# Stack blocks of 16 rows put on every sixth partition instead of 16 neighbouring ones

### What does this kernel compute?

```python
gate = einsum('bshd,bnhd->bhsn', q, km)          # km: mean key of a block of 32
vals, idx = top_k(gate, 4)                       # future blocks out, own block always in
scores = einsum('bihd,bjhd->bhij', q, k) * d ** -0.5
p = softmax(where(mask, scores, NEG))
o = einsum('bhij,bjhd->bihd', p, v)              # then a norm per head and Wo
g = silu(x @ w_gate) * (x @ w_up)                # 8 experts of 176, all computed,
out = einsum('teh,ehd,te->td', g, w_down, comb) + shared
```

### What was edited?

A block takes partitions `block, block + 6, ..., block + 90` instead of `16 * block` to `16 * block + 15`, in QS and KS alike, so that the matmul contracts the same 96 pairs in another order. Bias rows, constants and maxima stay on partitions 96 to 114, and the source of each DMA is the same.

```diff
                     for block, (of_q, of_k) in enumerate(BLOCKS):
-                        rows = slice(block * DH, (block + 1) * DH)
+                        rows = slice(block, R_BIAS, len(BLOCKS))
                         if which == 0:
                             sp.dma_start(QS[rows, b, :, :], src[of_q]).then_inc(q_stacked[b], 16)
                         else:
                             sp.dma_start(KS[rows, b, :, :], src[of_k]).then_inc(k_stacked[b], 16)
```

### What did one profiled run look like?

The page is one execution under the profiler, slowest core; times in us unless marked ns, Lnnn a source line. Parts: engine busy times, 40 slices in busy tenths (PEclk is TensorE's granted clock), DMA queues, the critical chain, the costliest instruction groups (busy, mean ns, idle before and its releaser), DMA issues. The chain is left out here.

```text
span 422.3 us, 6068 instructions
## 1 busy us (share of the span) xinstructions
PE 344.9 (82%) x2028; PEld 239.7 (57%) x2028; DVE 301.1 (71%) x857; ACT 170.7 (40%) x305; POOL 175.2 (41%) x121
## 2 busy tenths in 40 slices
PE   0796866649779989999999999999673988996981
PEld 0584654536546756676666666666562775443741
DVE  3867499857997877894554755674759859568694
ACT  1422742641224323235454444544203667747510
POOL 7663462562545633554255735575455000000023
PEclk9999889696999999999999999999985889899798
DMA  8700279999998311112111141110008000000011
GB/s 280 103 2 1 85 136 186 138 161 170 186 142 137 73 47 53 62 37 64 60 37 39 40 137 39 39 37 2 1 2 262 1 2 0 0 1 0 2 50 50
DMA packets 23605, 30.20 MB, mean 72 GB/s; under 512 B 3496, under 2 KB 19024, under 8 KB 23568
## 3 DMA queue, kind: packets, MB, share of 16 engines
q1 hardware_dynamic: 19542, 18.80, 24.3%
q10 hardware_dynamic: 4032, 11.01, 8.6%
HBM read 24.99 MB, written 4.82 MB: 71 GB/s over the span
## 5 line engine op out<-in xcount | busy, mean ns | idle before, releaser
L388 POOL TENSOR_TENSOR wl<-wr,wh 128x768 fp32r<-128x768 f32 x28 | 51.4, 1835 | 68.8 <-ACT wh L474 52.9
L530 ACT ACTIVATE PT<-bank 128x512 f32<-128x512 f32 (+1 forms) x88 | 44.3, 557 | 38.1 <-PE bank L953 38.0
L687 DVE TENSOR_REDUCE mx<-bank 128x1 f32<-128x384 f32 (+3 forms) x88 | 52.2, 636 | 8.4 <-PE bank L935 8.2
L150 PE MATMUL bank<-xh,wh 128*128 128x512 f32 x112 | 50.3, 449 | 4.4 <-DVE gb L812 1.4
L426 POOL TENSOR_TENSOR gl<-gb,gh 128x512 fp32r<-128x512 f32 x28 | 36.5, 1303 | 36.3 <-DVE gh L819 23.7
L152 PE MATMUL bank<-xh,wl 128*128 128x512 f32 x112 | 45.4, 406 | 0.0
L151 PE MATMUL bank<-xl,wh 128*128 128x512 f32 x112 | 45.3, 404 | 0.0
L934 PE MATMUL bank<-KS,QS 112*128 112x128 bf16 (+3 forms) x128 | 33.5, 313 | 14.1 <-DVE mx L687 7.4
L1214 POOL TENSOR_TENSOR left<-xn,x 128x256 f32<-128x256 f32 x8 | 7.0, 897 | 87.6 <-DVE xn L1441 87.6
L150 PE MATMUL bank<-wh,gh 128*128 128x256 f32 x112 | 37.3, 333 | 0.5 <-POOL gl L426 0.5
L537 ACT ACTIVATE th<-bank 128x512 f32<-128x512 f32 x28 | 16.7, 596 | 46.0 <-PE bank L152 45.9
(11 more groups left out here) (235 smaller groups left out, 832.3 us busy)
## 6 DMA issues: line engine op xcount, KB each, us to landing
wr<-in_w_chunks_dram ACTq DMA_DIRECT2D x28, 384.0 KB, 3.2
QS<-parts_dram SPq DMA_DIRECT2D x12, 256.0 KB
KS<-parts_dram SPq DMA_DIRECT2D x12, 256.0 KB, 9.3
parts_dram<-wp SPq DMA_DIRECT2D x12, 128.0 KB, 3.4
parts_dram<-x SPq DMA_DIRECT2D x12, 128.0 KB, 12.8
w_ai<-in_w_ai_dram SPq DMA_DIRECT2D x1, 1152.0 KB, 6.1
x<-in_x_dram SPq DMA_DIRECT2D x2, 512.0 KB, 6.3
KS<-in_x_dram SPq DMA_DIRECT2D x1, 1024.0 KB, 5.3
```

The source lines that it names most:

```text
L150: pe.matmul(out, l_hi, r_hi, start=start, stop=False, skip_group_check=skip)
L388: pool.tensor_tensor(wl[:, s % 3, :, :], wr[:, s % 2, :, :], wh[:, s % 3, :, :].bitcast(F32), ALU.subtract).then_inc(wl_ready, 1)
L530: act.activation(PT[:, k % 8, 0:n], bank[k % 2][:, 0:n], ACT.Exp, scale=float(DH) ** -0.5).then_inc(P_ready, 1)
L687: dve.tensor_reduce(mx[:, b * TB + i, heads[0]:heads[-1] + 1], bank[k % 2][:, 0:len(heads) * n].rearrange("p (h n) -> p h n", n=n), AX.X, ...
```

### How long did it take before?

| | us |
|---|---|
| median of 3 runs | 426.17 (425.14 to 426.6) |
| profiled execution | 424.12 |
| its span | 422.3 |
| PE / DVE / ACT / POOL busy in the span | 344.9 / 301.1 / 170.7 / 175.2 |
| queue of SyncE and queue of ScalarE, share of 16 DMA engines | 24.3% / 8.6% |

### Did it help?

New time over old: 0.9925, so faster.

The changed kernel takes 422.81 us (median of 6 runs, 422.2 to 424.21) against 426.28 us before (median of 6, 425.14 to 426.86). The ratio is 0.9925, with a 95% interval of 0.9906 to 0.9945: 3.5 us faster, where 5.6 us was forecast. The wait that the change was to take away is gone; more than half of what it won was lost again within 40 us.

What follows compares the result with a forecast made beforehand. The prediction took the kernel, where the change acts, as bound by its transfer queue, then VectorE. 5.1 us of wait plus 0.5 us of clock made 5.6 us, giving 420.6 us, range 416.5 to 424.5 us.

Steps and rivals of the forecast that it cites:

- the few neighbouring partitions limit the stacks, not the number of pieces: Stack loads: 104 to 143 GB/s, set by the few neighbouring partitions written; rows six apart should lift it.
- the stretch that the forecast named: Between 61.6 and 71.2 us, where stack loads were said to move at 104 to 143 GB/s.
- the whole wait goes: Before batch 0's first scores: at 1.5 times the load rate the wait goes entirely, 5.1 us of the gain.
- the slack: SyncE's queue: key stack done by 76 us, before the bias store; bias rows there at 87.5 us, TensorE at 90.3.
- the key stack done by 76 us: At 1.5 times the rate each stack takes 9 us instead of about 13, ending the key stack before the bias store.
- VectorE then sets the pace: After the wait goes, VectorE is the limit: 7.42 of 8 us and 9.85 of 10 us busy.
- TensorE's half clock costs nothing more: TensorE's lower clock at 97 to 105 us (0.70): only VectorE's free 0.58 us can come back, no loss counted.
- The sum: Gain of 5.1 us from the wait plus 0.5 us from the clock, 5.6 us, with later work moving up by it.

### Why was the prediction right, and which step of it failed?

The main cause of the gain is one wait. Before, TensorE stood for 5.38 us ahead of the first scores, and VectorE for 5.10 us, until the block-bias rows of batch 0 came; they stood behind that batch's key stack in SyncE's queue. Scattered rows let the stacks through faster, the queue was empty when the bias rows were ready, and the wait went: from the issue of the query stack to the first row maxima the kernel took 35.14 us instead of 41.03. With the fast stacks kept and the queue filled up with five more loads the wait was 5.16 us again, that stretch took 40.11 us, and the kernel took 426.36 us, against 426.52 for the kernel before (ratio 0.9997, 0.9971 to 1.0022). With the rows of batch 0 alone scattered it took 420.93 us, with those of batch 1 alone 425.29 us, against 425.65 us for the kernel before in that call.

- **That the few neighbouring partitions limit the stacks, not the number of pieces, was right.** The pieces stayed at 1 KB and as many, and the traffic rose from 104 to 143 GB/s to 200 to 243. (In the stretch that the forecast named it was 106 to 143, up to 70.4 us; the 104 is from the key stack.) It need not take rows far apart: on every second partition of 32 the stacks ran at about 183 to 228 GB/s.
- **That the whole wait goes was right; the slack was overrated.** The forecast had the key stack done by 76 us, with 1.5 times the old rate. Its own rows don't give 76: before, the key stack was issued at 75.54 us, a query stack 4 us shorter brings that to about 71 us, and with 9 us for the load it ends at about 80. The rate rose by about 1.8; the key stack was issued at 71.89 us, since it still waits for the levels of k, and its traffic ended between 81 and 82 us. The bias store was issued at 82.45 us: in time by about 1 us, not by 5.
- **That VectorE then sets the pace, so that TensorE's half clock costs nothing more, failed.** The sum counted 0.5 us as coming back from the clock and nothing as lost to it. In the trace after, 3.12 us were lost between the first maxima and the bias store of batch 1 (39.83 us instead of 36.71). Before, TensorE came out of its wait at half clock and needed all of the 8 us from 97 to 105 us, so it had no hole while VectorE worked on the block choice of batch 1. After, it came in at full clock, finished early and stood for 3.30 and 2.06 us waiting for VectorE. The granted clock was 1.2 GHz from 97.0 to 103.8 us, from within the first hole on, and from 110.6 to 114.1 us, just behind the second. Then VectorE waited in turn, through ScalarE, for TensorE's slower expert matmuls (1.59 us at once), and was busy for 6.10 of 8 us instead of 7.42. With both holes filled by matmuls whose results nobody uses, the clock stayed at 2.4 GHz, VectorE was busy for 7.91 of 8 us, the stretch took 36.96 us, and the kernel took 419.58 us, 6.1 us under the 425.65 us of the kernel before in that call. The forecast of 5.6 us comes near that kernel, not the one with the change alone, which won 3.5 us.

The Trainium skill, TensorE: Matmul & The Clock Gate, section "HAM oscillation — how this bites in real kernels", describes this pattern: bursts of matmuls with idle gaps between them, each burst after a gap beginning at the half clock. The trace agrees for the holes of 3.30 and 2.06 us, which VectorE made here; behind a later hole of 2.25 us, at 121.4 us, the clock stayed full.

In the kernel before the half clock behind the wait was cheap: with that wait filled, 36.32 us instead of 36.71 for the same stretch. So the change turned a wait of 5 us with a cheap fall of the clock into two short holes with dear ones.

Two things stay open. What decides whether the clock falls behind such a hole is not settled: in one execution with rows two apart holes of 3.31 and 1.63 us were followed by the full clock. That execution took 416.24 us, but 3.3 us of its lead over the kernel with filled holes lie behind the bias store of batch 1, and why is not known. And the first 55 us, ahead of all that was changed, took 1.1 to 2.2 us more in the five profiled executions with batch 0 scattered than in the three without, with a lower clock at 40 to 50 us (0.66 against 0.83); no run was made to tell why. It may be a cost of the change for which the forecast has no term.

### What carries over to other kernels?

When a small transfer is waited for, look at what stands ahead of it in its queue, and give that its rate: the partitions that a transfer writes are part of it, and 16 rows two or six apart came in at about 1.6 to 1.8 times the rate of 16 neighbours. When a wait is removed, ask what the engine does with its earlier start: if it only meets the next slower engine sooner, the hole moves, and for TensorE a short hole can bring the half clock for the work behind it. Where that work is needed at once, filling the hole can be worth more than it costs: here some 3 us for 21 idle matmuls, against the changed kernel, whose six runs all took 422.2 us or more. It is not the least time that was seen: with open holes four runs took 416.24 to 418.94 us, two with rows two apart and two with batch 0 alone scattered, against 419.58 us with the holes filled.

### What was not expected of the hardware?

The length of a hole does not tell whether the clock falls. In the changed kernel it fell at 110.6 us, behind a hole of 2.06 us, while it stayed full behind one of 3.31 us in an execution with rows two apart. A hole of 2.25 us at 121.4 us was followed by the full clock in the changed kernel, while with batch 0 alone scattered the clock fell in the same hole and stayed at half up to 124.3 us. The time goes with the clock: with the holes filled, four runs lay within 0.53 us (419.17 to 419.7, mean granted clock 0.939 in all); with batch 0 alone scattered and the holes open, the four ran from 418.27 us at a mean clock of 0.943 to 423.02 us at 0.923.
